# Two token stacks in one transpose, and their products at half height in pairs

### What is the reference?

```python
# first layer, x of 8 x 256 x 1024, one adapter of rank 16 for each batch entry
base = jnp.einsum('bsi,oi->bso', x, weight) + bias
low = jnp.einsum('bsi,bri->bsr', x, lora_a_weights[adapter_id])
delta = jnp.einsum('bsr,bor->bso', low, lora_b_weights[adapter_id])
h = base + scale[:, None, None] * delta
# second layer on h: 8 experts of rank 16, the two best by the gate
gate_logits = jnp.einsum('bsd,ed->bse', h, gate_w)
weights, selected = jax.lax.top_k(gate_logits, 2)
weights = softmax(weights)
result = jnp.einsum('bsd,od->bso', h, base_w) + base_b
w_full = jnp.sum(one_hot(selected, 8) * weights[..., None], axis=2)
low = jnp.einsum('bsd,erd->ebsr', h, lora_A)
result = result + 2.0 * jnp.einsum('ebsr,eor,bse->bso', low, lora_B, w_full)
return x + result
```

### What does the change do?

Both tiles' stacks now stand side by side in one array of 128 columns, 64 for each tile: 48 low-rank parts and 16 columns of ones. One transpose and one copy serve both. Each tile's product uses 64 rows of TensorE (rows 0 to 63 or 64 to 127), and the two tiles' products are issued one after the other into different banks. The stack matrix holds the adapter's rows twice and, for each tile, 8 bias rows high and 8 low: the 128 partial bias sums are folded to 8 by four steps of a DMA and a VectorE addition, in place of the products with ones and GpSimd's split. Routing of the first tile starts later, and the orders on ScalarE and VectorE are changed to match.

```diff
@@ TensorE
-            def bias_sums(b):
...
-                    ins = pe.matmul(ps[T_BANK + b % 2][0:STACK, 0:hi - lo], ones[:], p_hl[:, part, lo:hi],
-                                    start=(part == HI), stop=(part == LO))
...
-                pe.matmul(ps[T_BANK][0:STACK, 0:P], s_tok[:, 0:STACK], ident[:], start=True, stop=True).then_inc(s_tr, 1)
+            def transpose_stacks(b):
+                pe.wait_ge(s_tlo, TPB * b + TPB)
+                pe.matmul(ps[T_BANK][:, 0:P], s_tok[:], ident[:], start=True, stop=True).then_inc(s_tr, 1)
 
             def stack_product(h, bank, lo, hi, skip=0, start=False):
-                return pe.matmul(ps[bank][:, skip:skip + hi - lo], stack[:, h, :], c_st[:, lo:hi], start=start, stop=False,
-                                 skip_group_check=True)
...
+                rows = rows_of_tile(h)
+                return pe.matmul(ps[bank][:, skip:skip + hi - lo], stack[rows, :], c_st[rows, lo:hi], start=start, stop=False,
+                                 skip_group_check=True, tile_position=(h * HALF_ROWS, 0))
+
+            def first_stack_products(b):
+                pe.wait_ge(s_stack, b + 1)
+                pe.wait_ge(s_c, 16 * TPB * len(STACK_P) * (b + 1))
+                if b == 0:
+                    pe.wait_ge(s_brows, 16 * TPB * 2)
                 lo, hi = BLOCKS[0]
-                stack_product(t % TPB, CONV_BANK[t % TPB], lo, hi, skip=R).then_inc(s_eg, 1)
+                for h in range(TPB):
+                    stack_product(h, CONV_BANK[h], lo, hi, skip=R).then_inc(s_eg, 1)
...
                 first_block(t)
-                first_block(t + 1, between=[(2, lambda: transpose_stack(t)), (5, lambda: first_stack_product(t))])
+                first_block(t + 1)
...
-                product(b, P1, A_BANK, True, between=[(1, lambda: transpose_stack(t + 1)), (3, lambda: first_stack_product(t + 1))])
+                product(b, P1, A_BANK, True, between=[(1, lambda: transpose_stacks(b)), (3, lambda: first_stack_products(b))])
...
-                product(b, P2, A_BANK, False)
+                product(b, P2, A_BANK, False, between=[(3, lambda: transpose_weighted(t))])
+                if b:
+                    pe.wait_ge(s_side21, b)
+                product(b, P4, D_BANK, True)
                 stack_product(0, A_BANK, *half_cols[1], skip=SIDE)
-                if b:
-                    pe.wait_ge(s_side21, b)
-                product(b, P4, D_BANK, True, between=[(1, lambda: transpose_weighted(t))])
                 stack_product(1, D_BANK, *half_cols[1], skip=SIDE)
...
                 pe.wait_ge(s_u3, b + 1)
+                pe.wait_ge(s_side11, b + 1)
                 stack_product(1, B_BANK, *half_cols[2], skip=SIDE, start=True)
+                stack_product(0, A_BANK, *half_cols[2], skip=SIDE, start=True).then_inc(s_cfree, 1)
                 expert_products(1, wide2, B_BANK).then_inc(s_x22, 1)
-                pe.wait_ge(s_side11, b + 1)
-                stack_product(0, A_BANK, *half_cols[2], skip=SIDE, start=True).then_inc(s_cfree, 1)
@@ ScalarE, in a batch
-                copy_stack(t)
                 token_stack_high(t + 1)
-                exp_gap(t)
-                copy_stack(t + 1)
+                copy_stacks(b)
...
-                exp_gap(t + 1)
-                if b == 0:
-                    weighted_high(t)
+                exp_gap(t)
                 if b < B - 1:
                     x_high(b + 1, A11)
                     x_high(b + 1, A21)
+                exp_gap(t + 1)
+                weighted_high(t)
+                if b < B - 1:
                     act.wait_ge(s_prod, NP * b + P2 + 1)
                     x_high(b + 1, A12)
-                if b:
-                    weighted_high(t)
...
@@ VectorE
+            def fold_bias_sums(n):
+                rows = P >> (n + 1)
...
+                dve.tensor_tensor(bsum[0:rows, :], bsum[0:rows, :], folding[0:rows, :], ALU.add).then_inc(s_fold, 1)
...
-                routing(t + 1)
                 dve.wait_ge(s_p1, b + 1)
                 dve.wait_ge(s_prod, NP * b + P6 + 1)
...
-                if b == 0:
-                    weighted_low(t)
+                routing(t + 1, between=lambda: weighted_low(t))
                 if b < B - 1:
                     x_low(b + 1, 0, A11)
                     x_low(b + 1, 1, A21)
+                weighted_low(t + 1)
...
@@ DMA queue
+            def move_rows(n):
+
+                rows = P >> (n + 1)
+                if n:
+                    sp.wait_ge(s_fold, n)
+                sp.dma_start(folding[0:rows, :], bsum[rows:2 * rows, :]).then_inc(s_moved, 16)
```

More of the change, by code:

```diff
@@ L62 @@
 LC_ROWS = len(STACK_P) * R
-ONE_ROWS = (64, 96)
-STACK = ONE_ROWS[-1] + 1
+BROWS = 8
+HALF_ROWS = LC_ROWS + 2 * BROWS
+STACK = TPB * HALF_ROWS
+assert STACK == P
 T_BANK, W_BANK = 6, 7
@@ L150, in adaln_ffn @@
         ident = sb("ident", [P, P], F32R)
-        s_tok = sb("s_tok", [P, STACK + 1], F32R)
-        stack = sb("stack", [STACK, 2, P], F32R)
+        s_tok = sb("s_tok", [P, STACK], F32R)
+        stack = sb("stack", [STACK, P], F32R)
         lw = sb("lw", [P, 2, ER], F32)
@@ L170, in adaln_ffn, with rows_of_tile @@
         t1, b12, t2, t3, t4 = (tmp[:, n, :] for n in range(5))
+        folding = tmp[:].rearrange("p n w -> p (n w)")[:, 5 * HALF - W:5 * HALF]
+        def rows_of_tile(h):
+            return slice(h * HALF_ROWS, (h + 1) * HALF_ROWS)
         p_dram = nc.dram_tensor("p_dram", [2, P, W], F32).ap()
@@ L201, in adaln_ffn @@
         s_bparts = sem("bias_products_in_parts")
-        s_bias = sem("bias_summed")
-        s_bhi = sem("bias_high")
-        s_blo = sem("bias_ready")
+        s_moved = sem("bias_rows_moved")
+        s_fold = sem("bias_rows_folded")
+        s_brows = sem("bias_rows_ready")
         s_const = sem("constants_ready")
@@ L212, in adaln_ffn @@
         s_bzero = sem("bias_sums_cleared")
-        s_zero = sem("stack_and_c_preset")
+        s_zero = sem("stack_preset")
         s_as = sem("lora_a_slot_ready")
@@ L350, in load_c @@
             def load_c(p_rows):
-                for n, part in enumerate(STACK_P):
-                    sp.dma_start(as_f32(c_st[n * R:(n + 1) * R, :]), p_rows(part)).then_inc(s_c, 16)
+                for h in range(TPB):
+                    for n, part in enumerate(STACK_P):
+                        row = h * HALF_ROWS + n * R
+                        sp.dma_start(as_f32(c_st[row:row + R, :]), p_rows(part)).then_inc(s_c, 16)
+            def move_rows(n):
[3 more added lines that the diff above has]
+                sp.dma_start(folding[0:rows, :], bsum[rows:2 * rows, :]).then_inc(s_moved, 16)
             spill_first(0)
@@ L368, in _ @@
             load_row_tile(6, rows_of(7))
-            sp.wait_ge(s_zero, 1)
+            sp.wait_ge(s_tg, 4 * (NJ - 1))
+            sp.wait_ge(s_bacc, NB * 2 * KT)
+            move_rows(0)
             sp.wait_ge(s_free, NB * QP + NB)
@@ L373, in _ @@
                 sp.dma_start(p_dram[part], as_f32(p_hl[:, part, :])).then_inc(s_pst, 16)
+            move_rows(1)
             sp.wait_ge(s_clo, 7)
@@ L377, in _ @@
             sp.dma_start(wc_raw[:, wide1], lbf[:, SIDE:OUT0 + HALF]).then_inc(s_lbf, 16)
+            move_rows(2)
+            move_rows(3)
+            sp.wait_ge(s_bparts, 2)
+            for h in range(TPB):
+                for part in (HI, LO):
+                    row = h * HALF_ROWS + LC_ROWS + part * BROWS
+                    sp.dma_start(as_f32(c_st[row:row + BROWS, :]), as_f32(p_hl[0:BROWS, part, :])).then_inc(s_brows, 16)
             def bring_back(operand):
@@ L444, in _ @@
             pool.wait_ge(s_ident, 1)
-            step(pool.memset(as_f32(c_st[LC_ROWS // 32 * 32:ONE_ROWS[0], :]), 0.0))
-            step(pool.memset(as_f32(s_tok[:]), 0.0))
-            pool.memset(as_f32(s_tok[:, ONE_ROWS[0]:STACK:ONE_ROWS[1] - ONE_ROWS[0]]), 1.0).then_inc(s_zero, 1)
+            pool.memset(as_f32(s_tok[:]), 1.0).then_inc(s_zero, 1)
             def right_sum_parts(n, j, raw, operand):
@@ L497, in _ @@
             lora_a_slot(0)
[L499 to L504, removed]
             first_sum_parts(3)
@@ L578, in tile_high @@
                     operand_high(mt, 2, B22)
[L580 to L585, removed]
             def p_high(b):
@@ L599, in left_sum_high, with token_stack_high @@
                 split_high(act, s_hl[n][:, HI, :, :], quadrants[raw_of_s[n]]).then_inc(s_shi, 1)
+            def token_stack_high(t):
+                act.wait_ge(s_first, t + 1)
+                col = t % TPB * HALF_ROWS
+                src = ps[CONV_BANK[t % TPB]][:, 0:R].unsqueeze(1).to_broadcast([P, 2, R])
+                split_high(act, s_tok[:, col + R:col + 3 * R].rearrange("p (m r) -> p m r", r=R), src).then_inc(s_thi, 1)
             for h in range(2):
@@ L614, in _ @@
             g_block_high(7)
-            bias_high(0)
-            bias_high(1)
+            act.wait_ge(s_fold, 4)
+            act.wait_ge(s_pst, 32)
```

(87 more changed lines are left out.)

### What does the profiler show before the change?

The page is one execution under the profiler, slowest core; times in us unless marked ns, Lnnn a source line. Parts: engine busy times, 40 slices in busy tenths (PEclk is TensorE's granted clock), DMA queues, the critical chain, the costliest instruction groups (busy, mean ns, idle before and its releaser), DMA issues.

```text
span 345.6 us, 5151 instructions
## 1 busy us (share of the span) xinstructions
PE 340.9 (99%) x1896; PEld 312.2 (90%) x1896; DVE 220.5 (64%) x569; ACT 100.4 (29%) x230; POOL 96.4 (28%) x101
## 2 busy tenths in 40 slices
PE   8999999999999999999999999999999999999995
PEld 7999999999999998899899899899889889989984
DVE  4997898975964287638456555673763753845722
ACT  6563104042043231513312323321431331341110
POOL 3002603722958561500500410230050050050000
PEclk9999999999999999999999999999999999999999
DMA  8951488273161497160151043034035016012002
GB/s 253 288 193 62 159 309 264 96 281 141 61 189 38 157 419 305 61 206 4 61 138 73 30 126 114 3 117 154 1 112 158 0 69 202 1 62 88 0 31 93
DMA packets 20733, 44.21 MB, mean 128 GB/s; under 512 B 4579, under 2 KB 12003, under 8 KB 20452
## 3 DMA queue, kind: packets, MB, share of 16 engines
q1 hardware_dynamic: 20274, 43.72, 36.9%
q10 hardware_dynamic: 434, 0.16, 0.2%
HBM read 27.54 MB, written 16.64 MB: 128 GB/s over the span
## 4 chain that ended last, share of the span: by engine, by line
PE 93%; DMA 3%; DVE 3%; ACT 0%; issue 0%; DVEq 0%; SPq 0%
PE ps L1080 37%; PE ps L1001 26%; PE ps L1033 12%; PE ps L992 8%; PE ps L1061 6%; DMA x_raw<-xT 3%; PE ps L1045 2%; PE ps L973 1%; DVE s L253 1%; DVE x L253 1%; PE ps L1057 0%; PE ps L1010 0%; PE ps L1042 0%; DVE o_sb L907 0%; ACT x L250 0%
## 5 line engine op out<-in xcount | busy, mean ns | idle before, releaser
L1001 PE MATMUL ps<-wf_hl,wc_hl 128*128 128x456 f32 (+1 forms) x504 | 89.4, 339 | 0.0
L1001 PEld LDWEIGHTS ps<-wf_hl,wc_hl 128*128 128x128 f32 x504 | 82.7, 188 | 6.4
L1033 PE MATMUL ps<-g,x 128*128 128x264 f32 x384 | 49.8, 285 | 0.0
L1033 PEld LDWEIGHTS ps<-g,x 128*128 128x128 f32 x384 | 48.7, 188 | 0.7
L1080 PE MATMUL ps<-back,s 128*128 128x456 f32 x192 | 45.0, 370 | 0.0
L1080 PEld LDWEIGHTS ps<-back,s 128*128 128x128 f32 x192 | 35.6, 188 | 4.5
L717 DVE SCALAR_TENSOR_TENSOR bsum<-wf_hl,bc,bsum 128x456 f32<-128x456 f32 (+1 forms) x48 | 35.5, 787 | 0.5 <-DVE tmp L793 0.2
L1080 PE MATMUL ps<-back,x 128*128 128x456 f32 x144 | 33.8, 370 | 0.0
L479 POOL TENSOR_TENSOR x_raw<-x_raw 128x512 f32<-128x512 f32 x8 | 10.3, 1291 | 77.3 <-DVE x L253 77.3
L250 ACT ACTIVATE s<-x_raw 128x512 fp32r<-128x512 f32 x32 | 19.2, 627 | 40.7 <-POOL x_raw L483 21.1
L1080 PEld LDWEIGHTS ps<-back,x 128*128 128x128 f32 x144 | 26.5, 188 | 2.6
(11 more groups left out here) (103 smaller groups left out, 448.8 us busy)
## 6 DMA issues: line engine op xcount, KB each, us to landing
x_raw<-xT SPq DMA_DIRECT2D x8, 1024.0 KB, 5.5
back<-t_dram SPq DMA_DIRECT2D x7, 912.0 KB, 8.4
t_dram<-stg SPq DMA_DIRECT2D x2, 2280.0 KB, 7.6
out<-o_sb SPq DMA_DIRECT2D x16, 256.0 KB, 2.1
out<-o_sb SPq DMA_DIRECT2D x16, 228.0 KB, 2.0
wc_raw<-wc SPq DMA_DIRECT2D x6, 512.0 KB, 3.5
wf_raw<-wf SPq DMA_DIRECT2D x5, 580.0 KB, 5.3
t_dram<-stg SPq DMA_DIRECT2D x2, 912.0 KB, 4.9
```

The lines of the kernel that those rows point to most:

```text
L1001: ins = pe.matmul(block_sums(q, b), wc_hl[q % 2][:, a, k * P:(k + 1) * P], wf_moving[b][:, m, k, :], start=(k == 0 and n == 0), stop=(k == ...
L1033: ins = pe.matmul(ps[CONV_BANK[h]][:, 0:CW], x[:, 2 * h + i % 2, a, i // 2, :], g[:, m, i, :], start=(i == 0 and n == 0), stop=False, skip ...
```

### How fast was the old version?

| | before |
|---|---|
| time, median of 3 runs | 346.75 us (346.63 to 346.8) |
| the profiled execution | 347.44 us, span 345.6 us |
| granted TensorE clock, mean | 0.999 |
| PE busy | 340.9 us (99%), 1896 matmuls |
| DVE (VectorE) busy | 220.5 us (64%) |
| ACT (ScalarE) busy | 100.4 us (29%) |
| POOL (GpSimd) busy | 96.4 us (28%) |

### What did the forecast say?

TensorE was taken to bound the kernel where the change acts. 346.75 us, plus 1.5 us for batch 0, minus 3.4 us for the seven later batches, gave 344.9 us, 8 times in 10 between 341.5 and 349.5 us.

### Did it help?

Run time went up by 4.3%.

| | before | after |
|---|---|---|
| time, median | 346.77 us (6 runs, 346.46 to 347.04) | 361.09 us (6 runs, 360.44 to 363.73) |
| ratio, 95% interval | | 1.043 (1.041 to 1.045) |
| profiled execution, span | 347.44 us, 345.6 us | 360.48 us, 358.7 us |
| PE busy | 340.9 us (99%) | 345.7 us (96%) |
| batch 0, first block to first block | 28.10 us | 38.97 us |

A forecast was written before the change was run, and what follows sets the result against it.

The forecast's parts named there:

- folding the bias rows by DMA and VectorE is off the path: Added work replacing the six bias products: said to be off the path, so no time was counted for it.
- TensorE stands in batch 0: Batch 0's expert products: TensorE waits some 3 us, losing the bias saving, so batch 0 ends about 1.5 us later.
- The pairs save 0.35 to 0.5 us in a batch: Stack products of the seven later batches: each pair runs side by side, saving 0.35 to 0.5 us a batch.
- The forecast's 1.08 us: Six full-height stack products in a batch: 4 x 0.21 us for 456 columns plus 2 x 0.12 us for 248.
- The strongest way to slower: TensorE empties at 48 height changes, up to 0.16 us each, 7.7 us in all, about 351 us; slower overall 0.33.
- Bias products and one transpose gone: TensorE: six bias products gone save 1.05 us; one transpose fewer saves about 0.06 us a batch.
- The slack of the steady batches takes the later routing: Steady batches: routing of the first tile starts some 2.5 us later, and its slack absorbs that.

### Why was the prediction wrong?

The prediction was 344.9 us, faster than before, with a range from 341.5 to 349.5 us; the kernel took 361.09 us, 14.3 us more than before.

- **Main cause, and the step that failed: "folding the bias rows by DMA and VectorE is off the path".** It is on the path through the DMA queue. The last fold step's low part ends at 119.48 us, the bias rows are ordered to their place at 119.51 us, and behind them the seven stored operands at 122.33 us; before the change these were ordered from 115.91 us. The next x, queued behind them, landed at 143.8 us in place of 138.1 us. With the first four operands ordered ahead of the bias rows, and nothing else of the order changed but one wait, the kernel took 353.28 us: 7.8 of the 14.3 us are this one place in the queue. The Trainium skill, "DMA: Bandwidth & Descriptors", section "Queues, rings and completion order", says that on each DMA engine a queue's descriptors are consumed in ring order. The trace agrees: the same x, ordered at 131.05 and at 131.42 us, took 12.7 us to land behind late operands and 7.5 us behind early ones. The order of x itself coming later (131.05 against 128.36 us before) is not the cause, as it came no earlier in the kernel that gained the 7.8 us.
- **TensorE stands in batch 0, because ScalarE's exp and weighted copy stand behind the x copies.** The place was right, the size was not: about 3 us were forecast, 6.96 us came, since x was taken to land as before. A wait of 1.44 us for the first operand came on top, and slow products: from the expert products to the next transpose 3.72 us, at a granted clock of 0.50, against 2.05 us when x was early. With ScalarE's old order alone the kernel still took 359.88 us (one run), and the wait moved to the second expert products (5.67 us). With operands first and full height x landed at 139.0 us, nearly as early as was assumed, and this wait was 1.76 us.
- **The pairs save 0.35 to 0.5 us in a batch**, as the two tiles' half-height products run side by side. This step failed too: a batch got 0.54 us longer, 28.07 against 27.53 us. The two of a pair do run side by side: six more half-height products in a batch added 0.49 us, where six full-height ones cost 1.05 us. The forecast's 1.08 us for these was right, though it took the 0.12 us for 248 columns to be the distance of weight loads, which were 0.22 us apart; it is the distance of the matmuls' starts (240.37 and 240.49 us before the change). What its sum put at nothing is the change of height itself. With the same products at full height a batch took 27.40 us, so half height costs 0.67 us net, and the kernel with full height alone took 357.13 us, 4.0 us less. The six changes of height in a batch must then take 0.67 + 1.05 - 0.49 = 1.23 us, an estimate of 0.21 us each. The Trainium skill, "TensorEngine Tiling (Array Packing)", section "Tiling Modes", says that changing the tiling mode, not just the tile, drains TensorE. The trace agrees: 7.6 us of idle time with no recorded wait ahead of the 24 pairs, none at full height.
- **The strongest way to slower** named this mechanism, TensorE emptying at each of 48 changes of height, at up to 0.16 us a change and 351 us in all (added to 344.9 us, its 7.7 us give 352.6 us). The mechanism was right and a change somewhat dearer; the 351 us were too low mainly because the larger loss was the queue's.
- **Bias products and one transpose gone:** right. The bias products gave 1.03 us (1.05 us forecast; batch 0 started 1.44 us earlier, but 0.41 us of that came from ahead of them). A batch at full height was 0.13 us shorter (0.06 us forecast for the transpose). Batch 0's waits ate the early start.
- **The slack of the steady batches takes the later routing:** right; at full height a batch with the later routing was no longer than before.

With both edits, operands first and full height, the kernel took 348.70 us, so two causes account for 12.4 us. The remaining 1.9 us lie in batch 0, where TensorE waits 1.7 us for the second tile's token stack and, in the profiled execution, 1.8 us once more for the expert's low part. The first of these waits comes mostly from TensorE getting there earlier: the six products ahead of that transpose began at 125.84 us in place of 127.13 us before, 1.29 us earlier, while VectorE finished the stack at 128.91 us in place of 128.36 us, 0.55 us later. So the saving of the bias products ends in this wait. What made the stack later was not tried; that the fold's steps now stand ahead of the stack in VectorE's order is one possible reason.

### What carries over to other kernels?

Work that is off the compute path can still be on a queue's path: for every DMA order that waits for a new result, list what is ordered behind it, and when those transfers were needed. Half-height products pay only if enough of them stand together: here running the two of a wide pair side by side saved about 0.2 us, and going to half height and back cost about 0.4 us (estimates from the times per batch above). A saving made ahead of a wait, on a transfer or on another engine, is lost in the wait, so take the time at which the awaited result is there as the floor and add up only what comes behind it.

### What did the runs show of the hardware that was not expected?

Two waits of nearly the same length were followed by different clocks. With the operands first, TensorE waited 1.75 us for a token stack at 128.9 us, and the products of 131.2 to 133.7 us ran at a granted clock of 0.53. With full height as well, it waited 1.72 us at the same place, and the clock of 131.0 to 134.0 us was 1.00, the 2.4 GHz level. The six products that began at 131.26 us took 2.53 us, and at the full level such six take 1.40 us. In that second kernel a later wait of 1.76 us, ended at 140.81 us, was followed by the low level after all:

```profile
131.20:133.70 2.50, 2.50 (x9) 2.17 (x8) 2.30 (x9) 0.42 (x2) 2.34 (x4) 0.53 1.02 406
```
```profile
131.00:134.00 3.00, 3.00 (x17) 2.69 (x16) 2.79 (x10) 0.39 (x2) 2.67 (x4) 1.00 1.04 417
141.62:145.78 4.16, 4.16 (x15) 3.55 (x13) 3.02 (x8) 0.98 (x3) 0.00 (x0) 0.59 0.00 0
```

The wait of 1.44 us in the changed kernel left the clock at 1.00 (126.98 to 128.50 us), and the one of 2.62 us at full height alone was followed by 0.50 (127.7 to 130.3 us). So a short wait of the same length can cost more than a microsecond or nothing on top. What decides it is open, and each case here is one profiled execution.
